# One plain pair of row tiles instead of two, seven by Strassen's products, and three input tiles loaded after the first gathers

## What was changed

Pair 4 goes from the plain pairs to those by Strassen's products, which makes four plain products fewer, seven half-size products more, and one more period of the pattern at the end. The weights' differences, their rounding and splitting are interleaved anew with the remaining plain products and the last mixing. The count of hits and the spreading of its result each come one product or two later, and the products `("P5", 6)` and `("P5", 7)` move ahead of them. The loads of x2 to x4 and of the assignments move from the head of ScalarE's program to behind its first operations; the one-hot of the assignments on GpSimd moves behind its first subtraction. Tile 10's lower part goes from VectorE to GpSimd.

```diff
-PLAIN = [3, 4]
-PAIR_ORDER = [6, 7, 0, 1, 2, 5]
+PLAIN = [3]
+PAIR_ORDER = [6, 7, 0, 1, 2, 4, 5]
-for _s, _t in ((0, 1), (1, 2), (2, 5)):
+for _s, _t in ((0, 1), (1, 2), (2, 4), (4, 5)):
...
-PARKED_LATE = {0: [("D21", 3), ("D22", 3)], 1: [("D11", 4), ("D12", 4)], 2: [("D21", 4), ("D22", 4)]}
+PARKED_LATE = {0: [("D21", 3), ("D22", 3)]}
...
         # GpSimd
-            pool.wait_ge(assign_loaded, 16)
-            pool.tensor_scalar(one_hot_assign[:, :], assign_i[:, :], number[:, 0:1], None, ALU.is_equal).then_inc(assign_ready, 1)
...
-            for i in range(0, 8, 2):
+            lower(pool, 0, y_lo_even)
+            pool.wait_ge(assign_loaded, 16)
+            pool.tensor_scalar(one_hot_assign[:, :], assign_i[:, :], number[:, 0:1], None, ALU.is_equal).then_inc(assign_ready, 1)
+            for i in range(2, 8, 2):
                 lower(pool, i, y_lo_even)
             split_w(pool, "B21", 1)
             lower(pool, 8, y_lo_even)
-
-            pool.wait_ge(y_lo_even, 6)
+            lower(pool, 10, y_lo_even)
...
         # ScalarE
-            for i in range(2, X_BY_ACT):
-                load_x(act, i)
-            act.dma_start(assign_i[:, :], assignments[0, :].partition_broadcast(K)).then_inc(assign_loaded, 16)
...
-                if i in (10, 12):
-                    act.wait_ge(plain_done, 4 if i == 10 else 8)
+                if i == 10:
+                    act.wait_ge(plain_done, 4)
...
             bias_from_psum(0)
+            load_x(act, 2)
             bias_from_psum(1)
+            load_x(act, 3)
             bias_from_psum(2)
             bias_from_psum(3)
+            load_x(act, 4)
             act.wait_ge(cent_loaded, 16)
             act.activation(cent_parts[:, :, 0, :], ...
+            act.dma_start(assign_i[:, :], assignments[0, :].partition_broadcast(K)).then_inc(assign_loaded, 16)
...
             upper(11)
+            act.wait_ge(w_diff["T1"], 2)
+            round_w("T1", 0)
+            upper(12)
+            round_w("T1", 1)
+            upper(13)
             scores_from_psum(5)
             exponentials(5)
-            act.wait_ge(plain_done, 6)
-            act.wait_ge(w_diff["T1"], 2)
-            round_w("T1", 0)
-            round_w("T1", 1)
+            upper(14)
+            scores_from_psum(6)
+            upper(15)
             act.wait_ge(w_diff["T2"], 2)
             round_w("T2", 0)
             round_w("T2", 1)
-            upper(12)
...
         # VectorE
+            diff_w("T2", "B22", "T1", 0, ["=T3", "B22"])
             park("D22", 3)
-            lower(dve, 10, y_lo_even)
+            diff_w("T2", "B22", "T1", 1, ["=T3", "B22"])
             lower(dve, 11, y_lo_odd)
...
             lower(dve, 15, y_lo_odd)
+            split_w(dve, "T1", 0)
+            split_w(dve, "T1", 1)
             centre(6)
             find_hits(6)
+            take_e1(6)
+            sum_c11(6)
+            split_w(dve, "T2", 0)
             centre(7)
             find_hits(7)
+            diff_w("T4", "B21", "T2", 1, ["B21"])
+            split_w(dve, "T2", 1)
+            take_e1(7)
+            sum_c11(7)
+            dve.wait_ge(counted, 1)
+            dve.tensor_scalar(hit_any[:, :], ...
             dve.wait_ge(hits_ready, PAIRS)
             dve.tensor_reduce(query_bits[:, :], hits[:, :, :], AX.X, ALU.max, negate=True).then_inc(masks_ready, 1)
...
         # TensorE
             plain_product("D12", 3)
             plain_product("D22", 3)
-            plain_product("D12", 4)
             mix_next(12)
+            mix_next(13)
             score(5)
-            plain_product("D22", 4)
-            turn_scores(5)
-            mix_next(13)
-            plain_product("D11", 4)
-            plain_product("D21", 4)
             mix_next(14)
             mix_next(15)
+            turn_scores(5)
             score(6)
             whole_product("P1", 6)
             turn_scores(6)
+            whole_product("P2", 6)
             score(7)
-            whole_product("P2", 6)
+            whole_product("P1", 7)
             turn_scores(7)
-            whole_product("P1", 7)
+            whole_product("P2", 7)
+            whole_product("P5", 6)
             pe.wait_ge(hits_ready, PAIRS)
             # the count of the hits
-            whole_product("P2", 7)
+            whole_product("P5", 7)
             # the spreading of the count
-            for p, s in PRODUCTS[4:-1]:
+            for p, s in PRODUCTS[6:-1]:
                 whole_product(p, s)
```

More of the change, by code:

```diff
@@ L78 @@
 BLOCKS = ("C11", "C22", "C21", "C12")
-PLAIN_PRODUCTS = [(b, PLAIN[0]) for b in ("D11", "D21", "D12", "D22")] + [(b, PLAIN[1]) for b in ("D12", "D22", "D11", "D21")]
+PLAIN_PRODUCTS = [(b, PLAIN[0]) for b in ("D11", "D21", "D12", "D22")]
 TURN_OF = {}
@@ L399, in _ @@
             store("C12", 7)
-            for s, t in ((0, 1), (1, 2), (2, 5)):
+            for s, t in ((0, 1), (1, 2), (2, 4), (4, 5)):
                 load_c22(s)
                 if t != 5:
-                    load_c11(2 if t == 1 else 5)
+                    load_c11(PAIR_ORDER[PAIR_ORDER.index(t) + 1])
                 store("C11", t)
@@ L406, in _ @@
                 load_c12(s)
[L407 to L410, removed]
+                if s == 0:
+                    store_parked("D21", 3)
                 store("C22", s)
                 store("C21", s)
-                store_parked(*second)
-                if t != 5:
-                    load_parked(*PARKED_LATE[t][1])
+                if s == 0:
+                    store_parked("D22", 3)
                 store("C12", s)
@@ L426, in _ @@
             sp.wait_ge(stored_last, 32)
-            for done in stored_c11:
-                sp.wait_ge(done, 16 * len(PAIR_ORDER) // 2)
+            for n, done in enumerate(stored_c11):
+                sp.wait_ge(done, 16 * ((len(PAIR_ORDER) + 1 - n) // 2))
             sp.wait_ge(parked_stored, 16 * len(PLAIN_FINISHED))
@@ L509, in _ @@
             lower_left(("P5", 7))
+            lower_left(("P6", 6))
             make_s3(7)
             make_s2(7)
-            lower_left(("P6", 6))
             lower_left(("P6", 7))
@@ L535, in _ @@
                     add_parked(*PARKED_LATE[s][0])
-                before = PAIR_ORDER[PAIR_ORDER.index(s) - 1]
-                if p == "P5" and before in PARKED_LATE:
-                    add_parked(*PARKED_LATE[before][1])
+                if (p, s) == ("P5", 1):
+                    add_parked(*PARKED_LATE[0][1])
                 n = PAIR_ORDER.index(s) + 1
@@ L555, in _ @@
             pool.wait_ge(rest_ready, 1)
-            pool.wait_ge(again_loaded["C12"][1], 16 * (len(PAIR_ORDER) // 2))
+            pool.wait_ge(again_loaded["C12"][TURN_OF["C12", 5] % 2], 16 * (TURN_OF["C12", 5] // 2 + 1))
             pool.tensor_tensor(home("C12", 5), home("C12", 5), e1_of(5), ALU.add).then_inc(rest_ready, 1)
@@ L653, in _ @@
             round_w("T2", 1)
-            upper(12)
-            upper(13)
-            upper(14)
-            upper(15)
             def upper_left(product):
@@ L667, in upper_left @@
                 act.activation(left_parts(product)[0], left_source(product), ACT.Copy).then_inc(left_hi, 1)
-            scores_from_psum(6)
             upper_left(("P5", 6))
@@ L681, in _ @@
             round_w("T3", 1)
+            upper_left(("P1", 0))
+            upper_left(("P2", 0))
             act.wait_ge(w_diff["T4"], 2)
@@ L684, in _ @@
             round_w("T4", 1)
-            upper_left(("P1", 0))
-            upper_left(("P2", 0))
             for product in SPLITS[SPLIT_AT["P2", 0] + 1:]:
@@ L889, in _ @@
             diff_w("T3", "B22", "B12", 1, ["=T1", "B12"])
+            diff_w("T2", "B22", "T1", 0, ["=T3", "B22"])
             park("D22", 3)
-            lower(dve, 10, y_lo_even)
+            diff_w("T2", "B22", "T1", 1, ["=T3", "B22"])
             lower(dve, 11, y_lo_odd)
-            diff_w("T2", "B22", "T1", 0, ["=T3", "B22"])
-            diff_w("T2", "B22", "T1", 1, ["=T3", "B22"])
-            park("D12", 4)
             add_cond_bias(12)
[L897 to L901, removed]
-            add_cond_bias(13)
[L903 to L908, removed]
+            add_cond_bias(13)
             dve.wait_ge(parked_ready, 4 * len(PLAIN))
@@ L912, in _ @@
             lower(dve, 13, y_lo_odd)
+            diff_w("T4", "B21", "T2", 0, ["B21"])
+            centre(5)
             add_cond_bias(14)
             add_cond_bias(15)
+            find_hits(5)
             lower(dve, 15, y_lo_odd)
+            split_w(dve, "T1", 0)
+            split_w(dve, "T1", 1)
             centre(6)
             find_hits(6)
+            take_e1(6)
+            sum_c11(6)
+            split_w(dve, "T2", 0)
             centre(7)
             find_hits(7)
+            diff_w("T4", "B21", "T2", 1, ["B21"])
[3 more added lines that the diff above has]
+            dve.wait_ge(counted, 1)
+            dve.tensor_scalar(hit_any[:, :], ps_score_t[0:K, 0:1].to_broadcast([K, P]), 0.0, None, ALU.is_gt).then_inc(any_ready, 1)
```

(8 more changed lines are left out.)

## What the kernel has to compute

```python
y    = einsum('bct,bcd->bdt', x, cond_w[subjects]) + cond_b[subjects]     # then 2048 x 1024
dots = softmax(y @ centroids.T / 0.1)
hits = dots > 0.01
query_sel   = any(hits, axis=1)
cluster_sel = any(hits, axis=0)
row_sel     = cluster_sel[assignments]
dense = y @ ffn_w.T + ffn_b
out   = x + where(query_sel[:, None] & row_sel[None, :], dense, 0)
```

## Baseline

| | |
|---|---|
| median of 3 runs | 230.4 us (229.86 to 230.97) |
| the profiled execution | 230.73 us, span 228.9 us |
| granted TensorE clock, mean | 0.983 |
| TensorE (PE) busy | 216.9 us, 95% |
| VectorE (DVE) busy | 165.7 us, 72% |
| GpSimd (POOL) busy | 123.5 us, 54% |
| ScalarE (ACT) busy | 65.5 us, 29% |
| DMA | 31.15 MB, mean 136 GB/s |

### Profiler output for the unedited kernel

The page is one execution under the profiler, slowest core; times in us unless marked ns, Lnnn a source line. Parts: engine busy times, 40 slices in busy tenths (PEclk is TensorE's granted clock), DMA queues, the critical chain, the costliest instruction groups (busy, mean ns, idle before and its releaser), DMA issues.

```text
span 228.9 us, 3193 instructions
## 1 busy us (share of the span) xinstructions
PE 216.9 (95%) x1164; PEld 187.1 (82%) x1164; DVE 165.7 (72%) x224; ACT 65.5 (29%) x100; POOL 123.5 (54%) x91
## 2 busy tenths in 40 slices
PE   8399998999999999979999999999999999999992
PEld 7299997898888988877877888888888888888882
DVE  7138899998856809578279599958998578569573
ACT  0613477281003007034228222222222222222100
POOL 1053446330000000046885999989997997997405
PEclk9859999999999999999999999999999999999998
DMA  5999999300000000000201201686449148116613
GB/s 178 371 329 386 377 390 381 119 1 3 0 0 1 3 0 0 0 13 36 92 0 49 92 0 46 196 300 240 140 137 318 46 148 292 70 56 230 203 64 137
DMA packets 17182, 31.15 MB, mean 136 GB/s; under 512 B 4176, under 2 KB 4432, under 8 KB 17168
## 3 DMA queue, kind: packets, MB, share of 16 engines
q1 hardware_dynamic: 15552, 27.28, 34.6%
q10 hardware_dynamic: 1616, 3.69, 4.5%
HBM read 22.57 MB, written 8.39 MB: 135 GB/s over the span
## 4 chain that ended last, share of the span: by engine, by line
PE 82%; DVE 7%; issue 4%; ACT 2%; POOL 2%; DMA 1%; POOLq 1%; DVEq 0%; ACTq 0%
PE bank L1093 48%; PE bank L1078 19%; PE bank L1009 7%; PE ps_score_t L1028 4%; DVE y_all L725 3%; DVE y_lo L434 2%; PE ps_score L1104 2%; ACT y_hi L577 2%; DMA y_all<-x_dram 1%; PE ps_score L1039 1%; POOL y_lo L434 1%; DVE hits L737 1%; POOLq L106 1%; POOL y_all L553 1%; DVE B_lo L439 0%
## 5 line engine op out<-in xcount | busy, mean ns | idle before, releaser
L434 POOL TENSOR_TENSOR y_lo<-y_all,y_hi 128x1024 fp32r<-128x1024 f32 x7 | 16.7, 2381 | 69.9 <-ACT y_hi L577 69.9
L460 POOL TENSOR_TENSOR y_lo<-y_all,y_hi 128x512 fp32r<-128x512 f32 x32 | 45.9, 1438 | 10.7 <-ACT y_hi L667 10.5
L667 ACT ACTIVATE y_hi<-y_all 128x512 fp32r<-128x512 f32 x32 | 20.2, 632 | 63.3 <-PE bank L1093 59.8
L1093 PE MATMUL bank<-t_hi,y_hi 128*128 128x512 f32 x96 | 37.5, 390 | 0.0
L1093 PE MATMUL bank<-t_lo,y_hi 128*128 128x512 f32 x96 | 37.3, 389 | 0.0
L1093 PE MATMUL bank<-t_hi,y_lo 128*128 128x512 f32 x96 | 37.3, 389 | 0.0
L1009 PE MATMUL bank<-mix_w,y_all 128*128 128x128 f32 x256 | 33.5, 291 | 3.5 <-issue 3.5
L1009 PEld LDWEIGHTS bank<-mix_w,y_all 128*128 128x128 f32 x256 | 32.5, 206 | 4.1 <-issue 3.8
L577 ACT ACTIVATE y_hi<-y_all 128x1024 fp32r<-128x1024 f32 x16 | 16.7, 1057 | 45.3 <-DVE y_all L725 25.0
L1093 PE MATMUL bank<-B_hi,y_hi 128*128 128x512 f32 (+1 forms) x72 | 27.8, 387 | 0.0
L1093 PE MATMUL bank<-B_lo,y_hi 128*128 128x512 f32 (+1 forms) x72 | 27.6, 383 | 0.0
(11 more groups left out here) (112 smaller groups left out, 379.5 us busy)
## 6 DMA issues: line engine op xcount, KB each, us to landing
out_dram<-y_all SPq DMA_DIRECT2D x25, 256.0 KB, 2.9
y_all<-x_dram SPq DMA_DIRECT2D x11, 512.0 KB, 8.4
y_all<-x_dram SPq DMA_DIRECT2D x19, 256.0 KB, 3.2
b_raw<-ffn_w_dram SPq DMA_DIRECT2D x4, 1024.0 KB, 7.0
y_all<-x_dram ACTq DMA_DIRECT2D x4, 512.0 KB, 6.1
more<-x_dram SPq DMA_DIRECT2D x7, 256.0 KB, 4.0
x_parked<-x_dram SPq DMA_DIRECT2D x4, 256.0 KB, 4.6
mix_w<-x_dram SPq DMA_DIRECT2D x3, 256.0 KB, 2.5
```

The source lines that it names most:

```text
L434: eng.tensor_tensor(y_lo[i // 2 % 2][:, k, :, :], y_all[:, i, :, :], y_hi[i // 2 % 2][:, k, :, :].bitcast(F32), ALU.subtract).then_inc(sig ...
L460: pool.tensor_tensor(lo, left_source(product), hi.bitcast(F32), ALU.subtract).then_inc(left_lo, 1)
L667: act.activation(left_parts(product)[0], left_source(product), ACT.Copy).then_inc(left_hi, 1)
L1093: mm = pe.matmul(bank[:, columns], a[:, c, :], b[:, c, columns], start=(c == 0 and m == 0), stop=(c == HC - 1 and m == 2))
```

## Measured

The kernel now needs 1.0% more time.

The change makes the kernel slower: 232.79 us (232.11 to 234.0) beside 230.51 us for the kernel before on the same chip, a ratio of 1.0103 with a 95% interval of 1.0065 to 1.0141. The profiled execution took 232.17 us, its span 230.6 us.

A forecast was written before the change was run, and what follows sets the result against it. TensorE was taken to bound both stretches that the change touches. From 230.4 us, 2.2 us were taken off for pair 4 by Strassen's products and 3.9 us for the start, giving 224.3 us, range 220.8 to 228.4.

The forecast's parts named there:

- One half of the sum: The start: TensorE's wait before mixing and the slow mixing of two tiles shrink as gathers land earlier; 3.9 us gained.
- I count 1 us of new waits: Middle: VectorE has less TensorE time in which to make weights' differences and masks; 1 us lost.
- The half of the change that turns the plain pair into half products: Pair 4 by Strassen's products: 2.7 us of matmuls and 0.5 us of idle gained, 1 us of waits lost; gives 2.2 us.
- The 12 matmuls and their 2.7 us: Pair 4: 7 products of 12 matmuls instead of 4 of 24 take 12 matmuls, 2.7 us, off TensorE's path.
- Part of this should close; I count 0.5 us: Stretch between plain products and product stream: with left operands' buffers free, TensorE's 1.85 us idle shrinks by 0.5 us.
- The gathers land some 3 us earlier: Start: with ScalarE's last three x loads put behind, the weight gathers queued after them land some 3 us earlier.
- All loads of later tiles have slack: Start: later tiles' loads can come later without cost, so the start's gain counts as 3.9 us.
- counter-case: Start: one-hot ends near 22 us, its loads come 5.8 us late on the path, start's gain nil: 234.0 us; slower 0.07.

The follow-up runs named there:

- The start's part alone: Kernel before, with only the loads of x2 to x4 and of the assignments and the one-hot moved as in the change; pairs 3 and 4 stay plain: 228.05 us.

## Afterwards

### Why the prediction was wrong

The forecast was 224.3 us, 6.1 us faster. The kernel came out slower by 1% (ratio 1.0103, 1.0065 to 1.0141). One half of the sum held and the other had the wrong sign.

**The main cause.** Taking the second plain pair out of the middle took away some 22 us of TensorE work behind which VectorE had made and split the weights' differences while GpSimd was idle. In its place came half-size products, whose operands both engines have to make. Their work was now squeezed into a shorter stretch, side by side, and there they hold each other up. From the end of pair 3's plain products to the undisturbed stream of products, VectorE is busy 58.06 us of 62.91 (before, 39.38 of 58.78), GpSimd 46.65 us (before, 21.75), and TensorE stands still for 7.0 us (before, 1.85). With GpSimd's subtractions for two tiles nearly left out, both at times when GpSimd had idle time around them and was not on the chain, the kernel took 229.86 us and not 232.79; with VectorE's splitting of one weights' difference nearly left out, 230.61 us. So work of either engine is paid for on the path.

The starts of the profiled executions differ. Taken without them, from the end of pair 3's plain products to the end of the long run of matmuls, it took 148.75 us before and 152.96 us with the change, 149.68 us with GpSimd's two subtractions nearly left out and 150.69 us with VectorE's splitting nearly left out. No single run gave the whole loss back.

**The step that failed: "I count 1 us of new waits".** That was the price put on VectorE's having less cover. TensorE's new waits in that stretch are 5.2 us by the waits listed (7.0 less 1.85), and nearly 7 us by its length (4.1 us longer with 2.7 us less work). The half of the change that turns the plain pair into half products was priced at a gain of 2.2 us. The start's part alone, on the kernel before, took 228.05 us; the whole change took 232.79, so this half costs about 5 us. The 12 matmuls and their 2.7 us do go, and the stream of products still runs at 0.227 us a matmul; the new waits are about twice the 2.7 us or more. That VectorE would have less cover was seen; that its instructions would get longer beside GpSimd's was no part of the sum.

What the step left out could be read in the trace of before. Two splits of a weights' difference took 2.35 us there at 89 us, with GpSimd idle from 50 to 99 us; where GpSimd worked beside VectorE, one such split took 2.25 us (at 135 us).

The kernel before: VectorE's timeline, and the stretch from 50 to 99 us with the busy us of PE, PEld, DVE, ACT and POOL.

```profile
89.01 2.35 DVE L439 TENSOR_TENSOR t_lo<-b_raw,t_hi 128x1024 fp32r<-128x1024 f32 x2
...
135.08 2.25 DVE L439 TENSOR_TENSOR t_lo<-b_raw,t_hi 128x1024 fp32r<-128x1024 f32 x1
```

```profile
50.00:99.00 49.00, 49.00 (x266) 42.38 (x265) 32.15 (x44) 9.71 (x16) 0.00 (x0) 1.00 0.00 1
```

Taken one at a time, each engine seems to have room; but the splits had to move from the one kind of place to the other. VectorE's two splits of T1 took 4.53 us after the change.

The Trainium skill states this as a rule, in the page "SBUF — State Buffer", section "Who interferes with whom": a VectorE instruction with two SBUF inputs contends with a GpSimd instruction that reads SBUF, the contention is an exclusive lock, and the order of issue decides who is blocked. The traces here agree: with the splits cut to 128 x 64 elements two of them still took 2.55 us, ending with GpSimd's instructions beside them, while VectorE's additions that read one of their operands from PSUM kept their 0.68 us beside GpSimd.

**"Part of this should close; I count 0.5 us" failed too.** This was the idle time of TensorE around the last mixing. The score of pair 5 now waits 1.7 us for the lower parts of tiles 10 and 11, both made after the last plain product, one by either engine and so in turn (2.84 and 3.02 us). It is 1.7 us in every profile of the changed kernel and its variants; none of them was aimed at it.

**A wait that the forecast did not see** is in the order of ScalarE. GpSimd stood still for 4.03 us for a rounding that ScalarE had behind exponentials, and those waited for VectorE. With two roundings put ahead of these exponentials the kernel took 231.46 us, 1.6 us better by the ratios. More did not come that way: GpSimd then ran earlier, and TensorE waited 2.6 us for VectorE's hits, masks and first finished block. Moving GpSimd's work did little: made to wait for VectorE's splits, in the kernel with those two roundings put ahead, it gave 231.25 us, and its additions put later in the changed kernel 232.78 us.

**The start held in the main.** "The gathers land some 3 us earlier": mixing began at 7.79 us and not 10.56, and the first plain product 3.3 us earlier. The forecast counted 3.9 us. Alone, this part gave 2.7 us (ratio 0.9883, 0.9827 to 0.9939), which can't be told from 3.3; 3.9 us lies at the edge of the interval. With the whole change the lead was still 3.8 us when the first two tiles were mixed (13.24 and not 17.05 us), and some 0.5 us of it went in two of VectorE's subtractions, 1.46 and 2.61 us instead of 1.23 and 2.30, again beside GpSimd's work.

"All loads of later tiles have slack" did not quite hold. With the start's part alone the one-hot ended at 18.5 us, not 16.3, the loads held by it came 2.2 us later, and TensorE waited 0.9 us at 35 us for weights gathered behind them. The forecast's own counter-case had put this on the path, but at 5.8 us and with a one-hot that "ends near 22 us"; with the whole change it ended at 19.8 us, and TensorE had no such wait. That the counter-case's 234.0 us lies near the measured time is chance: it was not the one-hot that made the kernel slower.

The unexplained remainder is small: the last stores end some 0.8 us later after the last matmuls, and that was not tested.

### What to carry to other kernels

Before work is taken off the bounding engine, list what the other engines do under it, and ask where each piece will run then and beside what. Where VectorE combines two operands in SBUF while GpSimd does the same, add their times as on one engine, at the durations that a stretch with the other one idle shows; that is an estimate on the cautious side, since 4.25 us less of GpSimd's time gave 2.8 us here. A single wait mended in such a stretch may hand TensorE to the next one; here it gave back 1.6 us of a loss of 5.

### What the runs showed of the hardware

- The find of hits, an instruction of 128 x 128 elements, took 0.29 us with GpSimd idle and 2.29 us when it started while GpSimd subtracted a whole tile; with that subtraction nearly left out it met a half-tile sum and took 1.41 us. Here its length went with what GpSimd was in the middle of.
- The blocking showed both ways: a half-tile sum of GpSimd took 2.26 us beside VectorE's splits (at 88 us) and the same sum of the next pair 1.28 us where VectorE had no split (at 102 us).
- Small gathers of weights (16 KB each) landed in a median of 3.9 us and not 6.1 us once three loads of 512 KB had been moved behind the first gathers (those issued from 4 to 9 us, after and before).
- The same 32 mixing matmuls took 6.49 us at a mean granted TensorE clock of 0.57, so mostly at the lower of its two levels (1.2 GHz), before the change, where TensorE had paused 3.55 us ahead of them; 5.45 us at 0.69 after it, behind a pause of 0.76 us; and 3.81 us at 1.00 with the start's part alone, behind a pause of 0.68 us. The faster mixing gained nothing by itself: there TensorE then waited 2.7 us for the next gathers and began the next tile at 14.24 us, with the whole change at 13.39.
